# Linear attention into feed-forward: a later wait for a table, the first half's outputs and tail ahead, and idle products on TensorE

**Trace summary.** How to read it: one execution, slowest core, us unless ns; L and a number is a source line. 1 busy time by engine, 2 the same in 40 slices (tenths; PEclk the granted TensorE clock), 3 DMA queues, 4 the chain that set the end, 5 groups by cost and what they waited for, 6 DMA issues and landing times.

```text
span 341.4 us, 5353 instructions; the slowest of 8 cores (333.7 to 341.4 us)
## 1 busy us (share of the span) xinstructions
PE 296.9 (87%) x1946; PEld 236.4 (69%) x1946; DVE 206.5 (60%) x705; ACT 157.4 (46%) x250; POOL 80.7 (24%) x78
## 2 busy tenths in 40 slices
PE   0999969998769999999897699989988888989991
PEld 0599856687747777677785468878766666767781
DVE  2720200377977858757789267597676636585854
ACT  1545133540026677651443157623434557657860
POOL 2378300050250200350223402402234600020101
PEclk9999996999878999999999699999998999999997
DMA  6799910000000000004213112621980000000011
GB/s 170 184 229 243 224 40 0 3 2 0 2 0 0 1 2 0 0 7 79 52 21 69 24 32 57 123 63 33 234 192 0 2 0 2 0 1 3 0 31 31
DMA packets 41042, 18.39 MB, mean 54 GB/s; under 512 B 28868, under 2 KB 37944, under 8 KB 41016
## 3 DMA queue, kind: packets, MB, share of 16 engines
q1 hardware_dynamic: 36520, 10.90, 15.4%
q0 software_dynamic: 4208, 6.51, 7.6%
q10 hardware_dynamic: 288, 0.65, 0.8%
HBM read 12.88 MB, written 0.58 MB: 39 GB/s over the span
## 4 chain that ended last, share of the span: by engine, by line
PE 42%; DVE 23%; issue 9%; DMA 7%; SPq 6%; ACT 6%; POOL 6%; POOLq 0%; ACTq 0%; DVEq 0%
PE ps L1144 4%; DVE stats L261 3%; DVE ps L1252 3%; PE ps L1118 3%; PE ps L701 3%; PE ps L1125 3%; PE ps L702 3%; PE ps L91 3%; DMA bias_by_distance<-bias_row 3%; SPq L1334 2%; DMA wk_raw<-in_L_WK 2%; PE ps L1092 2%; PE ps L93 2%; PE ps L92 2%; POOL rstd L280 2%
## 5 line engine op out<-in xcount | busy, mean ns | idle before, releaser
L280 POOL TENSOR_TENSOR rstd<-rstd,minus_half 128x4 f32<-128x4 f32 x18 | 19.0, 1056 | 147.0 <-DVE rstd L267 147.0
L701 PE MATMUL ps<-hid_hi,h 128*128 128x512 f32 x128 | 51.4, 401 | 0.5 <-DVE hid_lo L788 0.3
L1252 DVE CUSTOM_DVE_ANT_0 ps<-ps,bias_q 128x224 f32<-128x224 f32 (+6 forms) x128 | 43.9, 395 | 11.4 <-PE ps L1092 11.1
L702 PE MATMUL ps<-hid_lo,h 128*128 128x512 f32 x128 | 50.4, 394 | 0.0
L1202 ACT ACTIVATE prob<-ps 128x512 f32<-128x512 f32 (+2 forms) x46 | 24.7, 541 | 31.9 <-PE ps L1125 31.5
L763 ACT ACTIVATE hid_hi<-ps,ff_scale 128x512 fp32r<-128x512 f32 x32 | 22.3, 698 | 16.6 <-PE ps L702 16.6
L1125 PEld LDWEIGHTS ps<-qcat,k_apart 128*128 128x128 f32 x152 | 25.2, 195 | 6.6 <-issue 2.2
L701 PEld LDWEIGHTS ps<-hid_hi,h 128*128 128x128 f32 x128 | 24.2, 189 | 7.5 <-DVE hid_lo L788 1.1
L788 DVE TENSOR_TENSOR hid_lo<-gelu,hid_hi 128x512 fp32r<-128x512 f32 x32 | 21.5, 688 | 12.2 <-ACT gelu L767 12.2
L1028 POOL TENSOR_TENSOR spread<-negpair,own_query 128x1024 fp32r<-128x1024 f32 x8 | 15.3, 1913 | 54.6 <-DVE negpair L1264 54.6
L1125 PE MATMUL ps<-qcat,k_apart 128*128 128x256 f32 (+3 forms) x152 | 27.0, 283 | 0.9 <-DVE qcat L1272 0.6
(11 more groups left out here) (166 smaller groups left out, 667.8 us busy)
## 6 DMA issues: line engine op xcount, KB each, us to landing
h<-in_L_h1t POOLq DMA_DIRECT2D x2, 1024.0 KB, 13.5
h<-in_L_h2t POOLq DMA_DIRECT2D x2, 1024.0 KB, 14.0
q_apart<-qcat SPq DMA_DIRECT2D x32, 64.0 KB, 2.3
k_apart<-kcat SPq DMA_DIRECT2D x16, 88.0 KB, 2.6
bias_k_lo_raw<-bias_by_distance SPq DMA_DIRECT2D x2, 512.0 KB, 16.8
k_apart<-kcat SPq DMA_DIRECT2D x16, 64.0 KB, 2.1
x<-in_x SPq DMA_DIRECT2D x2, 256.0 KB, 6.0
wk_raw<-in_L_WK ACTq DMA_DIRECT2D x1, 512.0 KB, 7.9
```

The source lines that it names most:

```text
L280: nc.gpsimd.tensor_tensor(rstd[:, cols], rstd[:, cols], minus_half[:, :], ALU.pow).then_inc(rstd_ready, 1)
L701: pe.matmul(ps[:, bank, :], w[:, k, o * P:(o + 1) * P], hid_hi[i][src][:, k, :], start=(k == 0), stop=False)
L702: return pe.matmul(ps[:, bank, :], w[:, k, o * P:(o + 1) * P], hid_lo[i][src][:, k, :], start=False, stop=(k == NB - 1))
L1252: nc.vector.tensor_tensor_reduce(out=o, in0=o, in1=backwards(bias_q[:, g, 0:cols]), scale=1.0, scalar=-FAR, op0=ALU.add, op1=ALU.max, accu ...
```

**Old kernel.**

- time, median of 3 runs: 340.55 us (339.35 to 342.04)
- time of the profiled execution: 343.89 us
- its span on the slowest core (2): 341.4 us
- spans of the 8 cores: 333.7 to 341.4 us
- busy on core 2: PE, DVE, ACT, POOL: 87%, 60%, 46%, 24%
- mean granted TensorE clock, core 2 and core 5: 0.954 and 0.974

**Task.**

```python
# block 1, linear attention: 16 heads of 64
Q = sigmoid(x @ W_Q); K = sigmoid(x @ W_K); V = x @ W_V      # per head
KV = einsum('bnhk,bnhv->bhkv', K, V)
num = einsum('bnhk,bhkv->bnhv', Q, KV)
den = einsum('bnhk,bhk->bnh', Q, K.sum(axis=1))[..., None] + 1e-08
out = (num / den).reshape(B, N, H * DV) @ W_fc
return layernorm(out + x) * gamma + beta
# block 2, feed-forward 128 -> 512 -> 512 -> 512 -> 128
h = silu(x @ w1.T * s1) * (x @ w2.T * s2)
h = gelu(h @ h1.T * s); h = gelu(h @ h2.T * s)
return h @ w3.T * s3
# block 3: local attention, 68 offsets, a bias per distance; block 4: feed-forward
```

**Change tried.** Three things. ACT's wait for both table transfers ahead of all Q blocks becomes a wait for the first alone, and the wait for the second stands at block 13. The order is new: the first half's spreads go between the projections 11 to 15, outputs 0 and 1 ahead of the last denominators, the four spreads 8 to 11 ahead of outputs 6 and 7, and the tail's parts 0 to 4 of the first half stand on DVE after spreads 11 (0, 1), 12 (2, 3) and 14 (4); xn is added by TensorE (identity times xn into the PSUM bank), and DVE reads the sum from PSUM. Products whose result nobody reads (`la_fill`) stand ahead of output 12 (4) and ahead of the turn of the first half (9); that turn is now inside the list, before outputs 13 to 15.

```diff
         def moments(dve, src, c):
             for t in tiles_of(c):
-                nc.vector.bn_stats(stats[:, t, :], src[:, t, 0:D])...
+                nc.vector.bn_stats(stats[:, t, :], src(t))...
...
+        def summed(t):
+            return ps[:, 6 + t // TC, t % TC * D:(t % TC + 1) * D]
...
                 if stage == LA:
                     dve.wait_ge(la_out_mm, c + 1)
-                    nc.vector.tensor_tensor(z[:, cols, :], ps[:, 6 + c, :]..., xn[:, cols, 0:D], ALU.add)...
...
-                moments(dve, z, c)
+                moments(dve, (lambda t: summed(t)) if stage == LA else (lambda t: z[:, t, :]), c)
...
-                    nc.vector.scalar_tensor_tensor(out=z[:, t, :], in0=z[:, t, :], scalar=mean_var[:, t, 0:1],
+                    nc.vector.scalar_tensor_tensor(out=z[:, t, :], in0=summed(t), scalar=mean_var[:, t, 0:1],
...
             extra = {1: [("weights", 0), ("weights", 1)], 3: [("weights", 2), ("weights", 3)], 5: [("sums", 0)], 10: [("fold", 0)]}
-            for n in range(N_Q - 2):
+            turns = {11: (0,), 12: (1, 2), 13: (3, 4), 14: (5,), 15: (6, 7)}
+            for n in range(N_Q):
                 order.append(("project", n))
                 if n > LAG and n % 2:
                     order += [("denominator", n - LAG - 1), ("denominator", n - LAG)]
                 order += extra.get(n, [])
-            order += [("spread", 0), ("project", N_Q - 2), ("spread", 1), ("project", N_Q - 1), ("denominator", N_Q - 4),
-                      ("denominator", N_Q - 3), ("spread", 2), ("spread", 3), ("spread", 4), ("denominator", N_Q - 2),
-                      ("denominator", N_Q - 1), ("spread", 5), ("spread", 6), ("spread", 7)]
-            outs = [("out", n) for n in range(N_Q)]
-            order += outs[:4]
-            for n in range(8, N_Q):
-                order += [("spread", n), *(outs[n - 4:n - 3] if n < 12 else ())]
-            return order + outs[8:]
+                order += [("spread", k) for k in turns.get(n, ())]
+            order += [("out", 0), ("out", 1), ("denominator", N_Q - 2), ("denominator", N_Q - 1)]
+            order += [("out", k) for k in range(2, 6)] + [("spread", k) for k in range(NF, NF + 4)] + [("out", 6), ("out", 7)]
+            for k in range(NF, NF + 4):
+                order += [("out", k), ("spread", k + 4)]
+            return order + [("out", N_Q - 4), ("first_turn", 0), ("out", N_Q - 3), ("out", N_Q - 2), ("out", N_Q - 1)]
...
+            def la_fill(count):
+                for _ in range(count):
+                    pe.matmul(ps[:, 4, :], wq_hi[:, 0:P], wq_hi[:, 0:CH], start=True, stop=True)
...
+                elif what == "first_turn":
+                    la_fill(9)
+                    turn_pe(pe, FF0, 0)
                 elif what == "out":
+                    if n == N_Q - 4:
+                        la_fill(4)
                     pe.wait_ge(qd_ready, n + 1)
                     pe.wait_ge(m_ready, 2)
+                    if f == 0:
+                        for k, t in enumerate(tiles_of(c)):
+                            pe.matmul(ps[:, 6 + c, k * D:(k + 1) * D], ident[:, :], xn[:, t, 0:D], start=(k == 0), stop=False,
+                                      skip_group_check=True)
...
+        BACK_BLOCK = NF + 5
...
-            act.wait_ge(table_out, 2 * 16)
+            act.wait_ge(table_out, 16)
...
                     act.wait_ge(q_mm, n + 1)
+                    if n == BACK_BLOCK:
+                        act.wait_ge(table_out, 2 * 16)
...
-                    if n in (11, 13, 15):
-                        tail(dve, LA, 0, (n - 11) // 2)
+                    for k in {11: (0, 1), 12: (2, 3), 14: (4,)}.get(n, ()):
+                        tail(dve, LA, 0, k)
...
-            tail(dve, LA, 0, 3)
-            tail(dve, LA, 0, 4)
...
-            elif what == "turn":
+            elif what == "turn" and step != ("turn", FF0, 0):
```

More of the change, by code:

```diff
@@ L260, in moments @@
             for t in tiles_of(c):
-                nc.vector.bn_stats(stats[:, t, :], src[:, t, 0:D]).then_inc(dve_own.sem, dve_own.up())
+                nc.vector.bn_stats(stats[:, t, :], src(t)).then_inc(dve_own.sem, dve_own.up())
             dve.wait_ge(dve_own.sem, dve_own.count)
@@ L307, in tail @@
                     dve.wait_ge(la_out_mm, c + 1)
-                    nc.vector.tensor_tensor(z[:, cols, :], ps[:, 6 + c, :].rearrange("p (t d) -> p t d", t=TC),
-                                            xn[:, cols, 0:D], ALU.add).then_inc(dve_own.sem, dve_own.up())
                 elif stage == WA:
@@ L339, in tail @@
                 dve.wait_ge(dve_own.sem, dve_own.count)
-                moments(dve, z, c)
+                moments(dve, lambda t: z[:, t, :], c)
                 if (stage, c) in FAST_TAILS:
@@ L361, in tail @@
                     dve.wait_ge(y_ready, NT * stage + TC * (c + 1))
-                    moments(dve, x, c)
+                    moments(dve, lambda t: x[:, t, :], c)
             elif k == 4 and stage != FF1 and (stage, c) not in POOL_XN:
@@ L517, in la_pe @@
                               start=True, stop=True).then_inc(spread_mm, 1)
+                elif what == "first_turn":
+                    la_fill(9)
+                    turn_pe(pe, FF0, 0)
                 elif what == "out":
+                    if n == N_Q - 4:
+                        la_fill(4)
                     pe.wait_ge(qd_ready, n + 1)
                     pe.wait_ge(m_ready, 2)
+                    if f == 0:
+                        for k, t in enumerate(tiles_of(c)):
+                            pe.matmul(ps[:, 6 + c, k * D:(k + 1) * D], ident[:, :], xn[:, t, 0:D], start=(k == 0), stop=False,
+                                      skip_group_check=True)
                     for k, t in enumerate(tiles_of(c)):
                         mm = pe.matmul(ps[:, 6 + c, k * D:(k + 1) * D], q[:, f, t * P:(t + 1) * P], m[:, f, :],
-                                       start=(f == 0 and k == 0), stop=(f == NF - 1), skip_group_check=True)
+                                       start=False, stop=(f == NF - 1), skip_group_check=True)
                     if f == NF - 1:
                         mm.then_inc(la_out_mm, 1)
+        BACK_BLOCK = NF + 5
         def la_act(act):
@@ L581, in la_dve @@
             dve.wait_ge(x_in[0], 16)
-            moments(dve, x, 0)
+            moments(dve, lambda t: x[:, t, :], 0)
             dve.wait_ge(table_src_in, 3 * 16)
@@ L591, in la_dve @@
             dve.wait_ge(x_in[1], 16)
-            moments(dve, x, 1)
+            moments(dve, lambda t: x[:, t, :], 1)
             dve.wait_ge(table_mm, 1)
```

**After the run.** Faster: a run takes 1.3% less time than it did.

| | before | after |
|---|---|---|
| time, median | 340.66 us | 336.23 us |
| lowest to highest of 10 | 339.31 to 344.66 | 334.55 to 338.67 |
| span of the slowest profiled core | 341.4 us (core 2) | 334.8 us (core 3) |
| spans of the 8 profiled cores | 333.7 to 341.4 | 329.9 to 334.8 |

The ratio after to before is 0.9869 with a 95% interval of 0.9826 to 0.9913: 4.4 us less, 1.3%. The forecast was 335.2 us. In the experiments, medians and ratios are those of the executions in which no pair of cores ran near a clock of 0.90 and that lie within 1.5% of the kernel's fastest; the kernel with the handoff alone loses two by this that show no such clock (341.44 and 342.00 us), so its figures flatter it.

A forecast was written before the change was run, and what follows sets the result against it. The slowest core bounds the kernel: core 2 through its late table, and DVE ahead of the feed-forward on every core. Terms 2.5 + 3 = 5.5 us gave a predicted 335.2 us, range 331.5 to 338.8.

The forecast's parts named there:

- The table wait: Ahead of second Q blocks: waiting at block 13 saves core 2 up to 5 us, counted 2.5; others 0 to 0.5.
- The handoff: Ahead of the feed-forward, every core: normalised tile about 2 us earlier, first products about 1 us faster; 3 us together.
- the earlier xn: Ahead of the feed-forward: 0.70 us addition leaves DVE, 1.18 us Q multiplications move behind; tile about 2 us earlier.
- 1 us of clock: First feed-forward products, 0.43 us each, run nearer half that as idle products and outputs fill waits; about 1 us.
- The later inversion: Second denominators come after two outputs, so the inversion starts about 1 us later, counted against the handoff's gain.
- The sum: Whole kernel: 2.5 us from the table wait plus 3 us from the handoff, 5.5 us in all; 335.2 us predicted.
- The idle products: Ahead of the feed-forward: with outputs they fill the waits, so first products speed up; part of about 1 us.
- The way to the other side: Outputs 13 to 15, turn and fill run at low clock ahead of the feed-forward, another core lags; 342 us.

The follow-up runs named there:

- Order and late wait alone: The kernel after without its 13 idle products and with xn added by DVE instead of TensorE; 338.92 us, ratio 0.9930 to the kernel before.

**Why the prediction was right, and which step missed.**

- **The main cause.** Two things made the kernel 4.4 us faster, and each alone gives less. (1) On every core the handoff from the linear attention to the feed-forward, from the first fold product to the first product of the hidden layer, became 4.2 us shorter (42.9 to 43.3 us before, 38.7 us after). About 0.9 us of that is given back later. With the handoff changed and the table wait left where it was, the kernel took 338.70 us, 0.9895 of the time before. (2) No profiled core is late through its reversed table any more. With the wait moved alone the kernel took 339.11 us, 0.9914 of the time before. The intervals of these two ratios and of the change's (0.9869) overlap. The times taken on one chip do not: all four executions with both changes, but without the idle products, took 335.59 to 336.10 us, every one with the wait alone 338.23 us or more, and every one with the handoff alone 336.38 us or more.
- **The table wait: right for the slowest core, too small for the others.** It was said that core 2, the slowest, lost about 5 us to it, that 2.5 us of the maximum would come back and that the others would gain 0 to 0.5 us. Moved alone it gave 0.86% of 342.18 us, which is 2.9 us (1.6 to 4.3 us by the interval); but over the executions the middle one of the eight cores also became 1.8 us faster (336.4 to 334.6 us), so late tables were common and no matter of one core. With the wait left in place one core's table came so late that the stretch around it took 25.1 instead of 16.9 us (from the first copy of kx to the first fold product) because ACT idled 11.57 us, TensorE 4.05 us, and the clock then fell.
- **The handoff: mechanism right, terms mis-sized.** It was put at 2 us for the earlier xn plus 1 us of clock. The normalised tile came 3.0 us earlier (33.1 to 30.0 us after the first fold product) and not 2: one more multiplication left the tail (0.6 us), and the earlier end of the first half's outputs brought 0.6 us net of the later inversion. About 0.5 us of it was lost again behind the turn. From the first feed-forward product to the first hidden one it took 4.7 instead of 6.4 us: 1.2 us of that is clock, near the 1 us forecast, since with xn added by DVE and a clock of 1.00 this stretch took 5.2 us; the other 0.5 us is the second half's addition, which had no term. The 0.9 us that the rest of the kernel gives back had none either; on one core it was 3.7 us. So 4.2 - 0.9 = 3.3 us, close to the forecast 3, is partly luck: gains too small and a loss left out cancel.
- **The later inversion: right.** It was put at 1 us; the second inversion starts 13.2 us after the first fold product instead of 12.3.
- **The sum.** The parts, 2.5 and 3 us, taken from the 340.55 us then known give 335.05 us, and the forecast says 335.2 us.
- **The idle products: wrong for the time.** They were named among what keeps the clock up. They do, in the handoff: without them it is 1.2 to 1.8 us longer and the stretch with the outputs behind the turn falls to a clock of 0.58. But from the first feed-forward product to the first hidden one it takes 4.7 us without them too, with outputs 13 to 15 directly ahead, and the kernel without them took 335.90 and 335.87 us, 0.9801 and 0.9841 of the time before, no longer than the change (336.23 us, 0.9869).
- **What the new order needs.** Order and late wait alone took 338.92 us, no better than the late wait alone (339.11 us); with TensorE's addition of xn it took 335.9 us, and with the idle products in its place 336.36 us. From the first copy of kx to the last store a core took 291.0 us with neither, 288.6 us with TensorE's addition, 288.5 us with the idle products, and 288.3 us with both: either helper brings 2.4 to 2.5 us, the second hardly anything. That much is measured. What the second helper takes off the handoff (1.0 to 1.8 us) is lost again in the local attention, as told below. Why one helper is so much better than none is argued only: with neither, the low clock lasted longer in the handoff and came back near 255 us on five of eight cores.
- **The way to the other side** was that the outputs behind the turn run at the low clock and hold up the feed-forward. They ran at the full clock, 24 products in 2.69 us. They did hold it up a little: from the turn to the first feed-forward product it is 3.6 us, against 3.1 us before.
- **Why the rest of the kernel grows.** Between the first score product of the local attention and its first exponential a core took 20.6 us before, 21.7 us (median) in the kernel after and 20.8 us with either helper taken out. There the score products wait for one transfer into q_apart, which takes 2.7 to 4.0 us from issue to landing instead of 2.1 us, and does so exactly on the 24 profiled cores on which a fetch of 16 KB of instructions starts while it is under way; on the 48 others the fetch starts at least 2.7 us later. These 24 cores are those of the kernels with both helpers, which have 21 more products on TensorE than the kernel before (13 idle, 8 of xn). That the longer program moved the fetch fits this but is argued, for no run moved the fetch alone. Counting TensorE's own idle time only, its score products waited 1.2 to 2.9 us for such transfers in two executions of the kernel after, 0.5 to 1.2 us before and 0.3 to 1.6 us with either helper taken out.

What stays open: which part of the longer program sets the moment of the fetch, and why single cores have one more piece at the lower clock in the local attention (core 3 of the kernel after, 234.7 us in the rest against a median of 232.6 us).

**What to carry to other kernels.**

In a program on eight cores, read a DMA wait on every core and not on one: in one profile this one cost nothing on six cores and 2.0 and 5.4 us on the other two, the maximum takes the worst, and over many executions the middle core lost 1.8 us as well; a wait belongs at the first instruction that overwrites the data. At the handoff between two stages, put the half that the next stage needs first, and let independent real work (here three outputs) stand between the turn and the next stage's first product, for the next stage's first products then ran at the full clock with idle products and without (4.7 us either way). Judge idle products by the time of the whole kernel: here they bought 1.2 to 1.8 us where they stand, and none at the end. When a stage far behind the edit grows, look among its DMA packets for instruction fetches that have moved.

**What the runs showed of the hardware that was not expected.**

- A late transfer costs more than its wait. With the reversed table costing one core 8.2 us, about 1.7 us of it was one group of 16 small products at the lower clock (3.75 instead of 2.08 us).
- A transfer lands late beside a fetch of instructions: with a 16 KB fetch starting while it was under way, a transfer of 64 KB landed after 2.7 to 4.0 us, and without one after 2.1 us (24 and 48 cores).
- DVE reads its operand from PSUM at the price of SBUF here: four moments take 0.89 us from PSUM (0.87 from SBUF), four products with gamma 1.12 us (1.14). The Trainium skill, "VectorE: DVE Perf Modes", section "Why PSUM operands drop a tier", says that an fp32 operand in PSUM is held to the plain rate; the trace agrees in so far as these operations are no faster from SBUF.
- Idle products aren't free when the clock is low: nine of 512 columns took 2.33 us in the kernel after and 3.65 us where DVE added xn, and there the turn waited for them.
